# Odd second-layer weight chunks fetched through GpSimd's DMA queue, and a closer wait before their matmuls

### What does this kernel compute?

```python
h = bit_linear(x, w1)              # 1024 -> 4096
h = depthwise_conv1d(h, conv_w, conv_b)   # 3 taps along the sequence
h = silu(h)
return bit_linear(h, w2)           # h is rounded to 8 bits per token, 4096 -> 1024
```

### What was edited?

The 32 weight chunks of a window were all issued by SyncE. Now the even ones are, and the odd ones are issued by GpSimd, which waits for the same matmuls as SyncE did. The matmuls of chunk c now wait for the conversion of their own pair, c // 2, in place of that three pairs further on.

```diff
             def issue_w2t(c):
                 if c >= 32:
                     return
+                qn = "sy" if c % 2 == 0 else "g"
                 if f == 0 and c < 2:
-                    q.wait("sy", "swi", sw_w2)
+                    q.wait(qn, "swi", sw_w2)
                 if c >= 2:
-                    q.wait("sy", "pe", PE_w2c[f][c - 2])
+                    q.wait(qn, "pe", PE_w2c[f][c - 2])
                 elif f > 0:
-                    q.wait("sy", "pe", PE_w2c[f - 1][30 + c])
+                    q.wait(qn, "pe", PE_w2c[f - 1][30 + c])
                 swn = "sw%d" % (c % 2)
-                SW_w2t[f][c] = (swn, q.op("sy", lambda e, S, c=c: e.dma_start(
+                SW_w2t[f][c] = (swn, q.op(qn, lambda e, S, c=c: e.dma_start(
                     out=w2sb[:, 1024 * (c % 2):1024 * (c % 2 + 1)],
                     in_=w2s[:, 1024 * c:1024 * (c + 1)]), sem=swn, k=16))
...
             for c in range(32):
-                q.wait("t", "gp", P_uq2[f][min(c // 2 + 3, 15)])
+                q.wait("t", "gp", P_uq2[f][c // 2])
                 q.wait("t", *SW_w2t[f][c])
```

### What does the profiler show before the change?

How to read it: one execution, slowest core, us unless ns; L and a number is a source line. 1 busy time by engine, 2 the same in 40 slices (tenths; PEclk the granted TensorE clock), 3 DMA queues, 4 the chain that set the end, 5 groups by cost and what they waited for, 6 DMA issues and landing times.

```text
span 3332.8 us, 34921 instructions; the slowest of 8 cores (3291.5 to 3332.8 us)
## 1 busy us (share of the span) xinstructions
PE 1619.3 (49%) x8464; PEld 852.6 (26%) x8464; DVE 1426.0 (43%) x4492; ACT 1321.2 (40%) x2201; POOL 559.6 (17%) x817
## 2 busy tenths in 40 slices
PE   0000025455555555565556555565656574645543
PEld 0000014131424141414141414141414141413130
DVE  1024326271727272717172626263635354535160
ACT  2444435352525253525352535252534343424131
POOL 0000012120212121211212121212020302020202
PEclk9999967576778687867786867786868677878775
DMA  6777500303030303030303030303031312121303
GB/s 200 224 208 220 158 19 8 106 24 91 28 99 26 101 20 108 20 107 20 107 20 108 20 107 20 106 21 102 26 95 32 95 32 79 36 82 33 89 26 101
DMA packets 112695, 260.30 MB, mean 78 GB/s; under 512 B 12656, under 2 KB 12656, under 8 KB 112496
## 3 DMA queue, kind: packets, MB, share of 16 engines
q1 hardware_dynamic: 93200, 196.19, 20.2%
q10 hardware_dynamic: 13824, 41.95, 4.3%
q0 software_dynamic: 5472, 19.93, 2.1%
HBM read 232.85 MB, written 25.17 MB: 77 GB/s over the span
## 4 chain that ended last, share of the span: by engine, by line
DMA 29%; PE 23%; DVE 15%; ACT 11%; issue 8%; DVEq 7%; POOL 4%; ACTq 2%; POOLq 1%; SPq 0%
DMA w2sb<-w2s 22%; PE pD L1063 7%; DVEq L58 7%; PE pE L1063 6%; PE pE L871 5%; DVE h L914 4%; POOL h L1049 3%; DVE h L922 3%; DMA tad<-w2T 3%; DMA tbc<-w2T 2%; DVE h L906 2%; ACTq L58 1%; DVE accP L941 1%; DMA w2s<-selh 1%; ACT k2i L1045 1%
## 5 line engine op out<-in xcount | busy, mean ns | idle before, releaser
L1063 PE MATMUL pD<-w2sb,h 128*128 128x512 bf16 x1024 | 428.5, 512 | 564.4 <-DMA w2sb<-w2s 391.8
L871 PE MATMUL pE<-xqw,w1t 128*128 128x258 bf16 x4352 | 560.0, 291 | 115.3 <-ACT hpre L880 62.6
L871 PEld LDWEIGHTS pE<-xqw,w1t 128*128 128x128 bf16 x4352 | 443.8, 104 | 225.1 <-issue 136.2
L1063 PE MATMUL pE<-w2sb,h 128*128 128x512 bf16 x1024 | 445.8, 530 | 44.2 <-DMA w2sb<-w2s 33.4
L880 ACT ACTIVATE hpre<-pE 128x258 bf16<-128x258 f32 x544 | 198.9, 387 | 349.9 <-DVE h L922 265.6
L1049 POOL TENSOR_SCALAR h<-k2i,onec,rccn 128x512 bf16<-128x512 int32 x272 | 289.9, 1073 | 197.1 <-ACT k2i L1045 197.1
L1045 ACT ACTIVATE k2i<-h,rcc 128x512 int32<-128x512 bf16 x272 | 194.4, 721 | 286.8 <-DVE h L1034 164.3
L1063 PEld LDWEIGHTS pD<-w2sb,h 128*128 128x128 bf16 x1024 | 72.8, 103 | 914.8 <-issue 914.5
L826 DVE COPY xqw<-xqw 128x8 bf16<-128x8 bf16 x16 | 3.0, 185 | 707.5 <-ACT xqw L819 707.5
L819 ACT ACTIVATE xqw<-pC 128x1024 bf16<-128x1024 f32 x32 | 33.2, 1039 | 552.9 <-PE pC L807 552.9
L922 DVE SCALAR_TENSOR_TENSOR h<-hpre,cwt,h 128x256 bf16<-128x256 bf16 x544 | 227.3, 480 | 11.2 <-issue 1.3
(11 more groups left out here) (185 smaller groups left out, 2243.1 us busy)
## 6 DMA issues: line engine op xcount, KB each, us to landing
w2sb<-w2s SPq DMA_DIRECT2D x544, 256.0 KB, 2.7
tad<-w2T ACTq DMA_DIRECT2D x32, 512.0 KB, 4.9
xin<-x SPq DMA_DIRECT2D x16, 1024.0 KB, 5.4
tbc<-w2T ACTq DMA_DIRECT2D x32, 512.0 KB, 4.6
stgF<-w1T POOLq DMA_DIRECT2D x32, 512.0 KB, 4.4
stgF<-w1T SPq DMA_DIRECT2D x32, 512.0 KB, 4.9
out<-stgF SPq DMA_DIRECT2D x32, 512.0 KB, 2.9
w2s<-stgb ACTq DMA_DIRECT2D x16, 256.0 KB, 4.6
```

Source lines behind the costliest of these rows:

```text
L871: lambda e, S, c=c, k=k, off=off, pf=pf: e.matmul(pE[:, off:off + 258], w1t[:, 4096 * k + 128 * c:4096 * k + 128 * (c + 1)], xqv[:, pf, k, :],
L1063: coff=coff: e.matmul(bank[:, 512 * jj:512 * (jj + 1)], h4[:, 256 * c + 128 * s:256 * c + 128 * (s + 1)], w2sb[:, coff:coff + 512], start= ...
```

### How long did it take before?

| | before |
|---|---|
| time, median of 2 runs | 3362.43 us (3360.23 to 3364.63) |
| profiled execution, its time | 3334.39 us |
| profiled execution, span | 3332.8 us |
| TensorE matmul busy | 1619.3 us (49%) |
| VectorE busy | 1426.0 us (43%) |
| ScalarE busy | 1321.2 us (40%) |
| GpSimd busy | 559.6 us (17%) |
| share of `w2sb<-w2s` transfers in the chain that ended last | 22% |

### What was predicted before the run?

The prediction took the w2 stage to be bound by its weight stream, through the round trip of two buffers. From 3362 us it added 119 (hold), 10 (late conversions) and 13 (GpSimd transfers): 3504 us, between 3430 and 3610 us.

### Faster or slower?

New time over old: 1.1082, so slower.

| | before | after |
|---|---|---|
| time, median | 3340.09 us (10 runs) | 3705.91 us (11 runs) |
| ratio, 95% interval | | 1.1082 (1.1059 to 1.1105) |
| span of the profiled execution | 3332.8 us | 3708.9 us |
| TensorE matmul busy | 1619.3 us | 1654.7 us |
| GpSimd busy | 559.6 us | 707.7 us |

The change made the kernel 366 us slower, where the prediction had 142 us. These lines of the page of the changed kernel answer to the earlier trace rows: groups (busy, mean ns, idle and what ended it), and DMA issues (us to landing).

The account below looks back on a forecast made before the run.

Parts of the forecast that it names:

- the hold at chunk 3: w2 stage: chunk 3's transfer waits behind all 16 GpSimd conversions, starting about 7 us later; 119 us over 17 windows.
- the pace of the stream: w2 stage: starting transfers on GpSimd may cost 0.05 us for each of 15 odd chunks, about 13 us over 17 windows.
- sign of no penalty: Prologue: GpSimd's transfers of 512 KB took 4.4 us against 4.9 us, read as no penalty for that queue.
- the work behind the last transfer: End of w2 stage: next tile's GpSimd conversions wait behind the last odd transfer; 0 to 1 us a window, 10 us.
- The other side: w2 stage: second queue shortens both landings, 0.4 us in 15 round trips, 102 us back, 3400 us; within 2%: 12%.
- the sooner start: Start of w2 stage: the closer wait lets chunk 0 start at most about 2.6 us earlier, swallowed by chunk 3's hold.

### Why was the prediction wrong?

Slower was forecast, and slower it was, but not by how much: 3504 us was forecast, between 3430 and 3610 us, 142 us above the before time of then. Measured were 3705.91 us against 3340.09 us, 366 us more.

**Main cause.** The w2 stage streams its weights through two buffers, so its pace is the round trip of a buffer: matmuls, issue, landing, matmuls. With the odd transfers issued by GpSimd, the trip of the odd buffer takes 5.32 us in place of 4.55 us, the mean of 14 trips in each of 14 windows. Of these 0.77 us, 0.46 us lie between the end of the matmuls and the start of the issue (0.54 us in place of 0.08 us), and 0.35 us between the start of the issue and the landing (3.136 us in place of 2.783 us); small terms take 0.04 us off. The matmuls of the odd chunks take no longer, 1.49 us against 1.51 us, so the lower granted clock of the stage (0.61 against 0.71) isn't a term of it. TensorE runs the chunks in order, so the even chunks keep the pace of the odd ones. 14 such trips give 10.8 us; measured was 75.8 us in place of 65.2 us for chunks 3 to 31, 10.6 us in each window.

That it is the issuer was shown by going back to SyncE for all transfers, with the transfer of chunk 3 held as long as in the changed kernel: chunks 3 to 31 took 65.7 us, and the kernel 3458.3 us. The other way round, with the odd transfers on GpSimd but the hold removed and the next tile's conversions moved out of the way, it still took 3518.81 us, against 3296.01 us with the closer wait alone (every transfer on SyncE, no hold). That it isn't two queues in each other's way was shown by putting all transfers on GpSimd: 3656.46 us, with 81.2 us for the same chunks.

**Right: the hold at chunk 3.** It was said that the transfer for chunk 3 would stand behind all 16 conversions on GpSimd's list and that chunk 3 would come about 7 us later, net of a start at most 2.6 us sooner, 119 us in all. Measured: 9.4 us later from chunk 0, 2.5 us sooner at the start, 6.9 us net. With the same hold put on SyncE and GpSimd issuing none of the weights, the kernel took 3458.3 us against 3333.49 us before, 125 us.

**Wrong: the pace of the stream.** The step that failed is the price of a transfer issued by GpSimd, "I add 0.05 us x 15 x 17, about 13 us". It measured 10.6 us x 17 = 180 us. The 0.05 us came from no row. The row taken as a sign of no penalty, 4.4 us to landing on GpSimd's queue against 4.9 us on SyncE's for 512 KB in the prologue, was no price for a round trip: it starts at the issue, so the 0.46 us that GpSimd needs more to begin are not in it. It also comes from a stretch in which the core moved up to 224 GB/s, against 124 GB/s in a w2 stage, so these transfers had others beside them. In the stage itself the same column shows 3.0 us on GpSimd's queue against 2.7 us in the kernel before. The Trainium skill, in "DMA: Bandwidth & Descriptors" under "Latency and other measured facts", gives about 1 us to the first byte for transfers issued by GpSimd and about 0.6 us for those by the hardware path. No row here shows the first byte; from the start of the issue to the next matmul the medians are 3.15 and 2.86 us, 0.29 us more on GpSimd, in the same direction and somewhat less. The issue instruction itself is 0.22 us longer, 0.54 us against 0.32 us; that this makes up most of the 0.29 us is likely but wasn't tested. The page doesn't say whether its figure holds the time before the issue, 0.46 us more on GpSimd here.

**Wrong: the work behind the last transfer.** It was said that the next tile's conversions on GpSimd need about 5 us, roughly the time of the last two chunks, so 0 to 1 us a window, 10 us in all. The 5 us were nearly right (two of them, of two instructions each, run from 2191.57 to 2196.14 us, 4.6 us), but they begin 3.29 us after the last issue is done, because the drain ahead of them waits until the transfer has landed: they start 0.80 us after the landing in all 15 windows with such work. Taking that drain away moved the idle time to the next drain, one instruction later. TensorE's transposes after the stage start 4.4 us later than before, about 66 us over these 15 windows. With the first two conversions placed among the transfers this was gone, and the time fell from 3565.8 to 3518.81 us.

**The other side.** It was held possible that a second queue would shorten the landings by 0.4 us. They became longer on both queues: 3.0 us when both are used, 2.7 us with all on SyncE, also with the hold there.

**The sum.** The terms for one window are -2.5 for the sooner start, +9.4 for the hold, +10.6 for the stream and +4.7 by the end of the second transposes, 22.2 us, and the windows measured 191.5 - 169.1 = 22.4 us. Over some 16 to 17 windows this is the 366 us. The predicted terms gave 8.4 us a window.

### What carries over to other kernels?

Where a stream through two buffers is bound by its round trip, a second issuing engine helps only if it shortens the trip. Here it bought nothing, and the slower issuer set the pace of both buffers, since their chunks are used in turn. Price an issuer by the time from the last reader's end to the next reader's start, not by landing alone, and count what stands before and behind it on its own list, its drains too. Split the measured trip of the slow buffer by its own rows: here a mean over all chunks (1.63 us in place of 1.50 us of matmuls) would have put a part of the loss down to slower matmuls, but these lay in the even chunks, off the path. When a change has two halves, look at each: the closer wait alone was 1.3% faster (3296.01 us against 3333.49 us), and the kernel with both halves took 3705.91 us.

### What did the runs show of the hardware that I had not expected?

- GpSimd starts a transfer 0.54 us after the end of the matmul that it waits for, SyncE 0.08 us after (medians); the issue takes 0.54 us on GpSimd and 0.32 us on SyncE.
- A drain on GpSimd behind a transfer that it issued waits for the landing: 3.29 us idle with the drain ahead of the first conversion, 2.46 us ahead of the second when only the drain there was left. The next conversion began 0.80 us (0.79 us in the second case) after the landing in each of 15 windows.
- SyncE's transfers landed in 3.0 us when GpSimd issued every other one, in 2.7 us when SyncE issued all. Why was not tested; it isn't on the path, since the even chunks, once landed, still wait 0.42 us in the mean for TensorE, the odd ones 0.16 us.
